# Attention over pairs of sequences, with four score products on the quarters of the TensorE array and the scaling of the probabilities moved from GpSimd to VectorE

**Profile.** One profiled execution on the slowest core, in us unless ns is written; L12 is line 12 of the kernel. 1 busy time (PEld: TensorE's weight loads), 2 busy tenths in 40 slices (PEclk: granted clock), 3 DMA queues, 4 the chain that ended last, 5 costly groups with the idle time before them and its releaser, 6 DMA issues.

```text
span 896.4 us, 27255 instructions
## 1 busy us (share of the span) xinstructions
PE 837.6 (93%) x9693; PEld 743.9 (83%) x9694; DVE 463.9 (52%) x1716; ACT 518.7 (58%) x1365; POOL 416.1 (46%) x561
## 2 busy tenths in 40 slices
PE   6999799999999998990979999999999999999994
PEld 5998688888788886750979999999999999999994
DVE  4665598988988887577632222222222222222221
ACT  2565577888888886462655555555555555555550
POOL 3343233323323233341025666666667666666653
PEclk9999799999999999895559999999999999999998
DMA  9440131231000000366012333332323333232332
GB/s 312 129 112 1 49 109 57 64 102 56 16 10 22 4 3 4 127 219 253 1 31 43 49 49 48 48 48 48 49 46 52 49 49 50 44 53 48 48 42 24
DMA packets 44092, 57.55 MB, mean 64 GB/s; under 512 B 7744, under 2 KB 37056, under 8 KB 44000
## 3 DMA queue, kind: packets, MB, share of 16 engines
q0 software_dynamic: 17024, 20.25, 14.6%
q1 hardware_dynamic: 23072, 29.50, 10.3%
q10 hardware_dynamic: 3904, 6.56, 2.1%
HBM read 34.60 MB, written 19.41 MB: 60 GB/s over the span
## 4 chain that ended last, share of the span: by engine, by line
PE 49%; DVE 2%; DMA 2%; issue 1%; POOL 0%; DVEq 0%; POOLq 0%
PE ps_h L1311 30%; PE ps_y L1320 14%; PE ps_h L1288 3%; PE ps_xt_moe L1301 2%; DMA out<-y_sb,dest 1%; DMA x_in<-normed_rows,source_i 0%; POOL out L1073 0%; PE ps_h L1279 0%; DVE running L1125 0%; POOL prob_in L1059 0%; DVE at_row L1158 0%; PE ps_h L1280 0%; DVE work L1139 0%; DVE work L1102 0%; DVE first L1104 0%
## 5 line engine op out<-in xcount | busy, mean ns | idle before, releaser
L1311 PE MATMUL ps_h<-x_t,w_tile 128*128 128x128 f32 x2432 | 285.0, 276 | 0.0
L1311 PEld LDWEIGHTS ps_h<-x_t,w_tile 128*128 128x128 f32 x2432 | 278.7, 193 | 0.1
L1205 DVE TENSOR_TENSOR hidden_t<-gated,ps_h 128x512 f32<-128x512 f32 x76 | 52.2, 687 | 248.2 <-PE ps_h L1311 248.2
L1253 ACT ACTIVATE w_tile<-W 128x1024 f32 x152 | 152.4, 1049 | 24.8 <-issue 24.7
L1320 PE MATMUL ps_y<-W,hidden_t 128*128 x608 | 143.7, 379 | 0.0
L1073 POOL DMA_INDIRECT out<-y_sb,dest x76 | 123.3, 1623 | 31.7 <-issue 28.3
L1247 ACT ACTIVATE x_t<-ps_xt_moe 128x256 f32<-128x256 f32 x76 | 29.2, 384 | 177.0 <-PE ps_xt_moe L1301 177.0
L586 POOL TENSOR_TENSOR store<-store,inv_sum 128x72 f32<-128x72 f32 x144 | 57.9, 430 | 141.4 <-DVE inv_sum L773 141.4
L1059 POOL DMA_INDIRECT prob_in<-prob_rows,prob_at x76 | 77.1, 1014 | 92.1 <-DVE weight L1214 81.7
L1320 PEld LDWEIGHTS ps_y<-W,hidden_t 128*128 128x128 f32 x608 | 109.8, 190 | 11.8
L1029 POOL DMA_INDIRECT x_in<-normed_rows,source x74 | 78.8, 1064 | 25.8 <-issue 22.1
(11 more groups left out here) (169 smaller groups left out, 1412.5 us busy)
## 6 DMA issues: line engine op xcount, KB each, us to landing
W<-w SPq DMA_DIRECT2D x16, 512.0 KB, 4.8
W<-patches SPq DMA_DIRECT2D x19, 384.0 KB, 6.2
out<-store SPq DMA_DIRECT2D x35, 128.0 KB, 1.8
normed_rows<-store SPq DMA_DIRECT2D x35, 128.0 KB, 1.7
W<-w ACTq DMA_DIRECT2D x8, 512.0 KB, 7.4
c_swap<-c_t SPq DMA_DIRECT2D x32, 69.8 KB, 2.1
rows<-txt ACTq DMA_DIRECT2D x3, 512.0 KB, 17.8
prob_in<-prob_rows,prob_at POOLq DMA_INDIRECT x76, 2.4
```

What stands on the lines that cost most here:

```text
L1253: last = act.activation(w_tile[par][:, k, :], W12[k][:, bass.ds(expert * (2 * HID), 2 * HID)], ACT.Copy)
L1311: mm = pe.matmul(ps_h[1 - par][:, half, c * P:(c + 1) * P], w_tile[1 - par][:, k, half * HID + c * P:half * HID + (c + 1) * P], x_t[1 - pa ...
```

**Timings so far.**

| | before |
|---|---|
| median time of 3 runs | 901.79 us (901.31 to 904.79) |
| time of the profiled execution | 898.2 us |
| its span | 896.4 us |
| TensorE busy | 837.6 us (93%) |
| VectorE busy | 463.9 us (52%) |
| ScalarE busy | 518.7 us (58%) |
| GpSimd busy | 416.1 us (46%) |
| 40 slices: TensorE | `6999799999999998990979999999999999999994` |
| 40 slices: VectorE | `4665598988988889887577632222222222222221` |
| 40 slices: ScalarE | `2565577888888886462655555555555555555550` |
| 40 slices: GpSimd | `3343233323323233341025666666667666666653` |
| 40 slices: granted TensorE clock | `9999799999999999895559999999999999999998` |

**Computes.**

```python
def _L0_attn_ref(x, W_dq, W_uq, q_ln_g, q_ln_b, W_dkv, W_ukv, kv_ln_g, kv_ln_b, W_o):
    ...
    cq = _layernorm(x @ W_dq, q_ln_g, q_ln_b)
    Q = cq @ W_uq
    ckv = _layernorm(x @ W_dkv, kv_ln_g, kv_ln_b)
    KV = ckv @ W_ukv
    K, V = (KV[..., :D], KV[..., D:])
    ...
    scores = jnp.einsum('bqhd,bkhd->bhqk', q, k) / math.sqrt(float(DH))
    mask = jnp.tril(jnp.ones((S, S), dtype=scores.dtype))
    scores = scores * mask
    scores = jnp.where(scores == 0, -jnp.inf, scores)
    attn = jax.nn.softmax(scores, axis=-1)
    out = jnp.einsum('bhqk,bkhd->bqhd', attn, v).reshape(B, S, D)
    return out @ W_o.T
...
h = _L0_tok_ref(x, ...)
h = jnp.concatenate([h, txt], axis=1)
h = h + _L0_attn_ref(_layernorm(h, axis=-1), ...)
h = h + _L0_ffn_ref(_layernorm(h, axis=-1), ...)
```

**Modification.** A step of attention now takes two sequences, so there are 32 pairs and 36 steps. The score tile holds the first sequence on partitions 0 to 63 and the second on 64 to 127, with the two halves of the heads side by side in two banks of PSUM; the four products of a slot (two sequences, two halves of the heads) go to the four quarters of the array. VectorE and ScalarE then work on tiles of 2 x 423 elements in one instruction where they had two, and VectorE also scales the probabilities. GpSimd only sets up constants there. The turned probabilities, now two tiles of twice the size, lie in the memory of the weights of the last experts, so that in attention only the first 3 of 8 experts' first halves of `W12` are loaded; SyncE loads the other five with the second halves at the start of routing, where ScalarE's queue had loaded the second halves. The turned probabilities and the products with the values share two PSUM banks in turn; projections and values share two others. Where removed lines are marked "...", they stand in the kernel above.

```diff
+TURNED = 2 * SLOTS * P
+EARLY = 3
...
@@ -504,27 +502,30 @@
 
 
     ALU, ACT, AX = env["ALU"], env["ACT"], env["AX"]
-    absorbed, w_v, c_t, c_swap, keys_in, o_t, v_sb, p_t, ident = (
-        env[n] for n in ("absorbed", "w_v", "c_t", "c_swap", "keys_in", "o_t", "v_sb", "p_t", "ident"))
+    absorbed, w_v, c_t, c_swap, keys_in, o_t, v_sb, ident = (
+        env[n] for n in ("absorbed", "w_v", "c_t", "c_swap", "keys_in", "o_t", "v_sb", "ident"))
+    GROUPS = [(o, k) for o in range(2) for k in range(3)]
     with ExitStack() as ctx:
         g_sb = [sb(ctx, f"g_sb{n}", [P, 2, SLOTS, PAIRS, ROWS]) for n in range(2)]
         blocked = sb(ctx, "blocked", [P, WIDTH])
-        key_rank = sb(ctx, "key_rank", [P, WIDTH], env["i32"])
+        masked = sb(ctx, "masked", [P, 2, WIDTH])
         lane_i = sb(ctx, "lane_i", [P, 2], env["i32"])
         lane = sb(ctx, "lane", [P, 3])
-        masked = sb(ctx, "masked", [P, WIDTH])
...
+        key_rank = sb(ctx, "key_rank", [P, WIDTH], env["i32"])
+        probs = [*(env["store"][:, n * 2 * WIDTH:(n + 1) * 2 * WIDTH].rearrange("p (o c) -> p o c", o=2) for n in range(2)),
+                 sb(ctx, "probs2", [P, 2, WIDTH])[:, :, :]]
+        p_t = [env["W12"][0][0:S, E * 2 * HID - (n + 1) * TURNED:E * 2 * HID - n * TURNED] for n in range(2)]
+        row_max = sb(ctx, "row_max", [P, 2, SLOTS])
+        row_sum = sb(ctx, "row_sum", [P, 2, SLOTS])
+        inv_sum = [sb(ctx, f"inv_sum{n}", [P, 2, SLOTS]) for n in range(2)]
+        ps_s = [ps(ctx, f"ps_s{n}", [P, 2, 512]) for n in range(2)]
+        ps_gv = ps(ctx, "ps_gv", [P, 2, 512])
+        ps_g = [ps_gv[:, k, 0:2 * REACH].rearrange("p (h t) -> p h t", h=2) for k in range(2)]
+        ps_v = ps_gv[0:S, :, 0:2 * P].rearrange("p k (i c) -> p i k c", i=2)
+        ring = [ps(ctx, f"ring{n}", [P, 512]) for n in range(2)]
 
         ranks_made, lanes_made, blocked_made = sem("ranks_made"), sem("lanes_made"), sem("blocked_made")
...
-        ALL = BATCH + 6
+        NP = BATCH // 2
         block = ctx.enter_context(nc.Block())
 
-        def run(eng, body):
-            for s in range(ALL):
-                body(s, s % 4, lambda k: 0 <= s - k < BATCH)
+        def run(body):
+            for s in range(NP + 4):
+                body(s, lambda k: 0 <= s - k < NP)
 
         def by_slot(tile, k):
 
-            return tile[:, OFFSETS[k]:OFFSETS[k] + 3 * KEYS[k]].rearrange("p (j c) -> p j c", j=3)
+            return tile[:, :, OFFSETS[k]:OFFSETS[k] + 3 * KEYS[k]].rearrange("p o (j c) -> p o j c", j=3)
+
+        def over_keys(tile, k):
+
+            return tile[:, :, 3 * k:3 * k + 3].unsqueeze(3).to_broadcast([P, 2, 3, KEYS[k]])
+
+        def turned_bank(s, r):
+
+            return ring[(7 * s + (r + 1 if r else 0)) % 2]
+
+        def sums_bank(s):
+
+            return ring[(7 * s + 1) % 2][:, 0:4 * SLOTS * ROWS].rearrange("p (i u q) -> p i u q", i=2, u=DK)
...
-                    sp.wait_ge(scores_done, (c - 3) * CHUNK)
+                    sp.wait_ge(v_done, (c - 3) * CHUNK // 2)
                     load_swapped(sp, env, c)
                 if c < 3 + E:
                     e = c - 3
                     sp.dma_start(W3[:, e * HK * D:(e + 1) * HK * D].rearrange("p (c d) -> p c d", c=HK),
                                  env["w3"][e].rearrange("(c p) d -> p c d", p=P)).then_inc(early_in, 16)
-                    sp.dma_start(env["W12"][0][:, e * 2 * HID:(e + 1) * 2 * HID],
-                                 env["w12"][e, 0:P, :]).then_inc(early_in, 16)
-            sp.wait_ge(early_in, 16 * E * 2)
+                    if e < EARLY:
+                        sp.dma_start(env["W12"][0][:, e * 2 * HID:(e + 1) * 2 * HID],
+                                     env["w12"][e, 0:P, :]).then_inc(early_in, 16)
+            sp.wait_ge(early_in, 16 * (E + EARLY))
...
+            for n in range(2):
+
+                pool.memset(p_t[n], 0.0).then_inc(pt_cleared, 1)
+            pool.wait_ge(pt_cleared, 2)
+
 
         @block.scalar
         def _(act):
-            def body(s, quarter, active):
...
+            def body(s, active):
+                def copy_projected(half):
+                    act.wait_ge(g_done, 2 * s + half + 1)
+                    if half == 0:
+
+                        after(act, scores_done, s - 1)
+                    for k in range(2):
+                        h = 4 * half + 2 * k
+                        for a in range(2):
+                            last = act.activation(
+                                g_sb[s % 2][:, a, :, h:h + 2, :].rearrange("p j h q -> p h j q"),
+                                ps_g[k][:, :, a * S:a * S + SLOTS * ROWS].rearrange("p h (j q) -> p h j q", q=ROWS),
+                                ACT.Copy)
                     last.then_inc(g_copied, 1)
-                def copy_turned(k):
...
+                def copy_turned(r):
+                    m, (o, k) = s - 3, GROUPS[r]
+                    act.wait_ge(pt_done, 6 * m + r + 1)
+                    if r == 0:
+                        after(act, o_done, m - 1)
+                        if m == 0:
+                            act.wait_ge(pt_cleared, 2)
+                    at = (o * SLOTS + 3 * k) * P
+                    act.activation(p_t[m % 2][0:KEYS[k], at:at + 3 * P], turned_bank(s, r)[0:KEYS[k], 0:3 * P],
+                                   ACT.Copy).then_inc(pt_copied, 1)
+
                 if active(0):
                     copy_projected(0)
+                if active(2):
+                    m = s - 2
+                    act.wait_ge(shifted, m + 1)
+                    act.activation(probs[m % 3], probs[m % 3], ACT.Exp, scale=float(DH) ** -0.5).then_inc(exp_done, 1)
+                if active(3):
+                    copy_turned(0)
+                if active(0):
                     copy_projected(1)
-                if active(2):
...
+                if active(4):
+                    m = s - 4
+                    act.wait_ge(o_done, m + 1)
+                    sums = sums_bank(s)
+                    places = [(2 * BODY_TILES + b // SPLIT) * P + b % SPLIT * HEAD_ROWS for b in (2 * m, 2 * m + 1)]
+                    if places[1] == places[0] + HEAD_ROWS:
+                        act.activation(
+                            o_t[:, :, places[0]:places[0] + 2 * HEAD_ROWS].rearrange("p u (i r) -> p i u r", i=2),
+                            sums[:, :, :, 0:HEAD_ROWS], ACT.Copy)
+                    else:
+                        for i in range(2):
+                            act.activation(o_t[:, :, places[i]:places[i] + HEAD_ROWS], sums[:, i, :, 0:HEAD_ROWS], ACT.Copy)
+                    by_kind = o_t[:, :, 0:2 * BODY_TILES * P].rearrange("p u (g b r) -> p u g b r", g=2, r=BODY)
+                    for i in range(2):
+                        last = act.activation(by_kind[:, :, :, 2 * m + i, :],
+                                              sums[:, i, :, HEAD_ROWS:S].rearrange("p u (g r) -> p u g r", g=2), ACT.Copy)
+                    last.then_inc(o_copied, 1)
                 if active(3):
-                    b = s - 3
...
+                    m = s - 3
+                    copy_turned(1)
+                    act.wait_ge(v_done, m + 1)
+                    after(act, o_done, m - 1)
+                    for i in range(2):
+                        last = act.activation(
+                            v_sb[2 * (m % 2) + i][:, :, 0:4:3, :].rearrange("p (k g) i d -> p k g i d", k=2),
+                            ps_v[:, i, :, :].rearrange("p k (g i d) -> p k g i d", i=2, d=DH), ACT.Copy)
+                    last.then_inc(v_copied, 1)
+                    for r in range(2, 6):
+                        copy_turned(r)
+            run(body)
 
         @block.tensor
         def _(pe):
-            def body(s, quarter, active):
-                par = quarter % 2
+            def keys_of(b, o, width):
+
+                if o:
+                    return c_t[PROJ:P, b * S:b * S + width]
+                at = b % CHUNK * S
+                return c_swap[0:PROJ, b // CHUNK % 4, at:at + width]
+
+            def body(s, active):
+                def project(half):
+                    b = 2 * s
+                    if half == 0:
+                        if b % CHUNK == 0:
+                            pe.wait_ge(keys_in[b // CHUNK % 4], 32 * (b // (4 * CHUNK) + 1))
+
+                        after(pe, v_copied, s - 3)
+                    after(pe, g_copied, 2 * s + half)
+                    at = b % CHUNK * S
+                    for h in range(2):
+                        pe.matmul(ps_g[0][:, h, :], absorbed[0:PROJ, 2 * half + h, :], c_t[0:PROJ, b * S:b * S + REACH],
+                                  start=True, stop=True)
+                        mm = pe.matmul(ps_g[1][:, h, :], absorbed[PROJ:P, 2 * half + h, :],
+                                       c_swap[PROJ:P, b // CHUNK % 4, at:at + REACH], start=True, stop=True)
+                    mm.then_inc(g_done, 1)
 
                 def scores():
```

(183 more changed lines are left out.)

54 lines of the change are left out of this document (removed).

**Effect.** Run time went down by 2.5%.

The changed kernel takes 880.1 us (median of 4 runs, 877.48 to 880.54) against 901.67 us (median of 4, 901.31 to 904.79) for the kernel before on the same chip: ratio 0.9747, 95% interval 0.9718 to 0.9776, 2.5% faster.

A forecast was written before the change was run, and what follows sets the result against it. The prediction took TensorE to bound attention: 32 pairs at 0.59 us less save 19 us, filling and draining cost 7, later weight loads nothing, so 12 us less, 890 us, with a range of 875 to 908.

The forecast's parts named there:

- TensorE sets the pace: Attention: TensorE is busy for all 50 us of the stretch, a pair takes 7.94 us, and no other engine passes it.
- scores at 20 ns an instruction: TensorE's scores in attention: from 34 ns to the values product's 20 ns; 72 take 1.44 us instead of 2.42.
- the change touches TensorE through the scores alone: TensorE's step in attention: only the scores change, bringing a pair from 7.94 to 6.96 us before waits.
- The 0.39 us allowed for loads and waits: TensorE's pair in attention: 6.96 us taken as 7.35, as stationary loads may overlap less and waits not all be hidden.
- VectorE takes the scaling on and still fits: VectorE in attention: 7.10 us per pair, less 0.7 and perhaps 0.9, plus about 1.2 for scaling, makes 6.7.
- GpSimd had held VectorE up: VectorE's 144-wide subtraction in attention: 638 ns, held up by some 0.35 us by GpSimd's scaling beside it.
- The steps save 32 times 0.59, 19 us: Attention's steps: 32 pairs, each 0.59 us shorter, save 19 us.
- Filling and draining cost 7 us: Ends of attention: a pipeline of pairs takes longer to fill and drain, charged at 7 us.
- The later weight loads cost nothing: Routing: the weights loaded later lie there, with no cost expected.

**Why the prediction was right.**

The forecast was 890 us, within 875 to 908, with faster as the likeliest outcome. The kernel came to 880.1 us from 901.67, a ratio of 0.9747 (0.9718 to 0.9776). The direction and the mechanism held, except that more of TensorE's step changed than its scores; the gain was larger than the 12 us forecast, 21.6 us in the medians and 17.8 us in the two spans.

**The main cause is that the score products on TensorE run on four quarters of the array at once instead of two.** TensorE set the pace before, busy for 50 of 50 us in the middle of attention. Its scores took 2.42 us of every 7.94 us per pair of sequences and now take 1.22 of 7.21 (36 products, 72 instructions). With nothing altered in the changed kernel but the order of the products, so that only two quarters have work at a time, the scores took 2.09 us, the step 8.08 us and the kernel 903.84 us, against 903.35 for the kernel before (ratio 1.0019, 1.0003 to 1.0035). That kernel kept the pairs, the scaling on VectorE and the later weight loads; without the four quarters they give nothing. The Trainium skill ("TensorEngine Tiling (Array Packing)", section "Key Properties") says that different tiles can execute their weight loads and matmuls in parallel; the trace agrees: in the changed kernel a round of four score instructions, one on each quarter, starts every 61 ns (16 rounds from 233.11 to 234.08 us), and in the kernel before a round of two did, too (16 rounds from 230.55 to 231.52 us).

**TensorE sets the pace, and scores at 20 ns an instruction would bring a pair to 6.96 us; with waits, 7.35.** The mechanism is right, and the rate was taken too cautiously: the scores came to 17 ns an instruction (1.22 us for 72). That the change touches TensorE through the scores alone was wrong. Turning the probabilities takes 0.44 us more per pair: its six groups and the product with the values now share two banks of PSUM, and TensorE waits there for ScalarE's copies, 0.32 us per pair in the matmuls' own wait. The projections take 0.20 us more, the product with the values 0.14 less. So 0.73 us of the 1.20 saved in the scores arrived. The 0.39 us allowed for loads and waits stood for 0.47 us of such changes; that the two are close is in part luck. With the copies cut to a third of their columns (two thirds of the turned probabilities left out) the matmuls' wait was gone, the step fell to 6.93 us and the time to 872.51, so these waits cost time, and ScalarE's copies out of PSUM are what stands next behind TensorE. The Trainium skill ("TensorEngine Tiling (Array Packing)", section "PSUM Bottleneck") says that tiling speeds TensorE up and not the copies out of PSUM, which may become the bottleneck after a fourfold speedup. The trace shows the beginning of it, after a twofold speedup of the scores alone: 0.32 us of waiting in 7.21.

**VectorE takes the scaling on and still fits, 6.7 us per pair.** Right in what follows from it, and 0.3 us too much: 6.40 us, with 0.81 us of waiting for the scores in each step. **GpSimd had held VectorE up by about 0.35 us per sequence.** Right: in the kernel before with the scaling on VectorE the 144-wide subtraction takes 302 ns instead of 638, and with the scaling back on GpSimd in the changed kernel the 288-wide one takes 1139 ns instead of 450. The Trainium skill ("SBUF — State Buffer", section "SBUF: two separate sides") describes a port pair that the two engines lock against each other for a whole instruction when a VectorE operation with two inputs in SBUF meets a GpSimd operation that reads SBUF, as the scaling does; the traces agree in that one subtraction of three bears the whole wait. But it was never on the path: both of these kernels took the time of their partners (902.66 beside 903.35 us, 879.79 beside 880.1 us). The move of the scaling is worth nothing that these runs resolve (for the kernel before, a ratio of 0.9993, 0.9972 to 1.0014).

**The steps save 32 times 0.59, 19 us.** This term was mis-sized. A pair costs 0.73 us less, not 0.59, and 32 times that is 23.4 us: the scores took 1.22 us and not the 1.44 that 20 ns an instruction would give, and the rest of the step took 0.08 us more than allowed.

**Filling and draining cost 7 us.** Mis-sized as well, by less. Attention as a whole, from its first projection to its last copy, is 18.7 us shorter in the trace (267.2 to 248.5 us), so of the 23.4 us filling and draining gave back 4.7. From the last mask to the last copy it takes 18.1 instead of 11.1 us, but that last mask now covers two sequences and so stands for one single step of 3.97 us more. For attention the two terms together are the whole error: 12 us were forecast, 4.4 came on top from the steps and 2.3 from the filling, which is 18.7. Both had been sized too cautiously, in the same direction.

**The later weight loads cost nothing.** Right: routing takes 42.6 us in both traces. The 13 loads run at about 400 GB/s and are over at 411 us; the small store that comes after them in SyncE's queue is issued only at 437.75 us, when its data are there.

What stays open: the first projection starts 2.7 us later and the output stage is 2.5 us shorter, at a granted clock of 0.97 instead of 0.88. The two nearly cancel, and no run looked for their causes, but they vary without the change, too. In the traces of the changed kernel and of its three variants, which have the same code ahead of attention, the first projection starts at 95.0 to 97.8 us and the output stage takes 46.6 to 48.0 us, and the two latest starts (97.0 and 97.8) have the two shortest output stages (46.6 us both). The timed difference of 21.6 us is larger than the 17.8 of the two spans, as the kernel before was profiled in an execution of 898.2 us, just below the lowest of its 19 runs (898.42 to 906.5 us).

**What to carry to other kernels.**

Where one engine is busy all the time, go through its step part by part and look for a part whose rate per instruction is worse than that of a neighbour in the same timeline: here 34 ns in the scores beside 20 in the product with the values pointed to 0.98 us to be saved per pair; the scores lost 1.20, and 0.73 arrived in the step. Two independent items side by side can supply the tiles that one item leaves empty on the array. A hold-up that can be seen in a row (638 ns instead of 302) was worth nothing here, because the engine that suffered it waited afterwards anyway; and once TensorE was faster, the copies out of its banks were the next wait.

**What the runs showed of the hardware.**

- A round of score instructions takes 61 ns in the mean with two quarters at work and with four, and about as long (58 to 62 ns) with 24, 48 or 69 moving columns: the two further quarters were free.
- Two groups of products that use different diagonals overlap where one ends and the other begins for 0.17 us: 72 instructions took 2.09 us in one row, where twice 36 in two places took 2.42.
- With a third of the columns a copy out of PSUM still takes more than half the time: 481 ns for 384 columns, 269 ns for 128.
- A VectorE subtraction with both inputs in SBUF took 1139 ns beside GpSimd's scaling and 450 ns without it (128x288), and one of the three in a row bore the whole wait: the other two took 310 and 577 ns beside it, 301 and 580 ns without.
